# Null exps written three times by ScalarE, and other forms of normalising and copying in the second projection

## The diff under test

In the attention, ScalarE computes the exps of the null scores three times, twice straight into the 16-bit tile that is turned and once in 32 bits; GpSimd's two copies into that tile are gone, and its counts of steps fit. In the projection, the clamp of the root is gone: the reciprocal is taken at once, and its bound (1e12) is applied inside the normalising multiply. The high part of k is made by such a multiply from PSUM and no longer copied from the 32-bit k. VectorE takes the turned keys of tiles 1, 3 and 5 as well as 6 and 7, ScalarE those of 0, 2 and 4. The two last row copies of the queries go from VectorE to ScalarE.

```diff
@@
         pe.wait_ge(s["rows"], 16 * (2 if hf else 3))
         pe.wait_ge(s["q_normed"], NT)
     if n == 0 and k == 1:
-        pe.wait_ge(s["k_normed"], NT)
+        pe.wait_ge(s["k_hi"], NT)
     if n * USES + k >= 2:
         pe.wait_ge(s["use_done"], n * USES + k - 1)
@@
         if q < NT - 2:
             pe.wait_ge(s[f"rows{q // 2}"], 32)
         else:
-            pe.wait_ge(s["rows_last"], 2 * (q - NT + 3))
+            pe.wait_ge(s["rows_last"], q - NT + 3)
+            pe.wait_ge(s["rows_q"], q - NT + 3)
         end = (q + 1) * P
         for a in range(0, end, 512):
             z = min(end, a + 512)
@@
 def project_tile(nc, t, pe, hf, i, j):
     s, W = t["sems_b"][hf], HALF * DB
-    x, w, done = (("xqT", "wq", "q_normed"), ("xlT", "wk", "k_normed"), ("xlT", "wv", "v_lo"))[j]
+    x, w, done = (("xqT", "wq", "q_normed"), ("xlT", "wk", "k_hi"), ("xlT", "wv", "v_lo"))[j]
     out = (t["psM0"][:, i % 2 * W:(i % 2 + 1) * W], t["psM1"][:, i % 2 * W:(i % 2 + 1) * W], t[f"psO{i % 2}"][:])[j]
     if i >= 2:
@@
             act.wait_ge(s[n + "_turned"], k + 1)
             a.activation(t[n][:, :, k * P:(k + 1) * P], psX[j][:], ACT.Copy).then_inc(s[n + "_done"], 1)
+        def copy_query_rows(k):
+
+            act.wait_ge(s["qa_done"], k + 1)
+            cols = slice(k * P, (k + 1) * P)
+            a.activation(t["qb"][0:DB, :, cols], t["qa"][0:DB, :, cols], ACT.Copy).then_inc(s["rows_q"], 1)
+
         def take_values(i):
             act.wait_ge(s["proj"], i * 3 + 3)
             a.activation(t["v1"][:, i, :, 0:DB], ps[2][i % 2][:], ACT.Copy).then_inc(s["v_hi"], 1)
@@
                         act.wait_ge(s["summed"], (i - 2) * 2 + j + 1)
                     a.activation(sq[:, i % 2, j], ps[j][i % 2][:], ACT.Square).then_inc(s[name], 1)
-            if 3 <= i <= NT:
+            if 3 <= i <= NT and i % 2:
                 take_turned(i - 3, 1)
             if 0 < i < NT:
                 take_values(i)
@@
                 take_values(i)
             if i >= 2 and i != NT:
                 take_turned(i - 2, 0)
+            if i >= NT:
+                copy_query_rows(i - 2)
     @block.gpsimd
     def _(pool):
@@
     def _(dve):
         v = nc.vector
-        def copy_rows(of, i):
-
-            dve.wait_ge(s[of + "_done"], i + 1)
+        def copy_key_rows(i):
+
+            dve.wait_ge(s["ka_done"], i + 1)
             cols = slice(i * P, (i + 1) * P)
-            v.tensor_copy(t[{"qa": "qb", "ka": "kc"}[of]][0:DB, :, cols], t[of][0:DB, :, cols])\
+            v.tensor_copy(t["kc"][0:DB, :, cols], t["ka"][0:DB, :, cols])\
              .then_inc(s["rows_last"], 1)
+
+        def scaled_rows(to, i, j, name):
+
+            v.scalar_tensor_tensor(out=to, in0=rn[:, i % 2, j].unsqueeze(2).broadcast_to([P, HALF, DB]), scalar=1e12,
+                                   in1=ps[j][i % 2][:], op0=ALU.min, op1=ALU.mult).then_inc(s[name], 1)
         def take_turned(k):
@@
                 divide_b(nc, t, dve, 0, HALF - 1, 1)
             if i > 0:
                 split_values(i)
+            if i >= 4 and i % 2 == 0:
+                take_turned(i - 3)
             dve.wait_ge(s["rooted"], i + 1)
-            v.tensor_scalar(root[:, i % 2], root[:, i % 2], 1e-12, None, ALU.max).then_inc(s["rn"], 1)
-            dve.wait_ge(s["rn"], i * 2 + 1)
             v.reciprocal(rn[:, i % 2], root[:, i % 2]).then_inc(s["rn"], 1)
-            dve.wait_ge(s["rn"], i * 2 + 2)
+            dve.wait_ge(s["rn"], i + 1)
             for j, (to, name) in enumerate(((qn, "q_normed"), (kn, "k_normed"))):
                 if j == 0 and i >= 2:
                     dve.wait_ge(s["q_scaled"], i - 1)
                 if j == 1 and i >= 2:
                     dve.wait_ge(s["k_lo"], i - 1)
-                v.tensor_tensor(to[:, i % 2], ps[j][i % 2][:],
-                                rn[:, i % 2, j].unsqueeze(2).broadcast_to([P, HALF, DB]), ALU.mult)\
-                 .then_inc(s[name], 1)
+                scaled_rows(to[:, i % 2], i, j, name)
             dve.wait_ge(s["k_normed"], i + 1)
             if i >= 2:
                 dve.wait_ge(s["ka_turned"], i - 1)
-            v.tensor_copy(kp[:, i % 2, :, 0, :], kn[:, i % 2]).then_inc(s["k_hi"], 1)
+            scaled_rows(kp[:, i % 2, :, 0, :], i, 1, "k_hi")
             if i == 0:
                 split_values(i)
+        take_turned(NT - 3)
         take_turned(NT - 2)
         dve.wait_ge(s["q_hi"], NT)
         v.tensor_tensor(qp[:, 1, :, 1, :], qc[:, 1], qp[:, 1, :, 0, :], ALU.subtract).then_inc(s["q_lo"], 1)
-        copy_rows("qa", NT - 2)
-        copy_rows("ka", NT - 2)
+        copy_key_rows(NT - 2)
         take_max_b(nc, t, dve, hf, 0, 0)
         take_turned(NT - 1)
-        copy_rows("ka", NT - 1)
+        copy_key_rows(NT - 1)
         take_max_b(nc, t, dve, hf, 0, 1)
-        copy_rows("qa", NT - 1)
         take_max_b(nc, t, dve, hf, 0, 2)
@@
         def exp_null(n):
             act.wait_ge(s["null_sub"], n + 1)
+            w = NT * NNULL
+            for to in (turn[:, T_P1:T_P1 + w], turn[:, T_P1B:T_P1B + w]):
+                a.activation(to, nullx[:].rearrange("p t n -> p (t n)"), ACT.Exp)
             a.activation(nullp[:], nullx[:].rearrange("p t n -> p (t n)"), ACT.Exp).then_inc(s["null_exp"], 1)
         def head(n, par):
@@
         def maximum(n):
-            base = n * 6 + 1
+            base = n * 4 + 1
             step = [0]
             def run(ins):
@@
             pool.wait_ge(s["pool_chain"], base)
             if n > 0:
                 pool.wait_ge(s["null_parts"], n)
+                pool.wait_ge(s["use_done"], use(n - 1, USES - 1) + 1)
             p.tensor_tensor(nullx[:], null[:], nm[:].unsqueeze(2).broadcast_to([P, NT, NNULL]), ALU.add)\
              .then_inc(s["null_sub"], 1)
             m1, m2, m3 = (turn[:, T_M + i * NT:T_M + (i + 1) * NT] for i in range(3))
@@
             run(p.tensor_tensor(m3, rest[:], m2, ALU.subtract))
             pool.wait_ge(s["null_exp"], n + 1)
             w = NT * NNULL
-            run(p.tensor_copy(turn[:, T_P1:T_P1 + w], nullp[:]))
-            run(p.tensor_copy(turn[:, T_P1B:T_P1B + w], turn[:, T_P1:T_P1 + w]))
             p.tensor_tensor(turn[:, T_P2:T_P2 + w], nullp[:], turn[:, T_P1:T_P1 + w], ALU.subtract)\
              .then_inc(s["null_parts"], 1)
```

More of the change, by code:

```diff
@@ L1181 @@
 OUT_RING = OUT_LAG + 1
-B_SEMS = ("rows rows0 rows1 rows2 rows_last proj q_sq k_sq summed rooted rn "
+B_SEMS = ("rows_q rows rows0 rows1 rows2 rows_last proj q_sq k_sq summed rooted rn "
           "q_normed k_normed q_scaled q_hi k_hi v_hi q_lo k_lo v_lo qa_turned ka_turned qa_done "
```

## What the kernel has to compute

```python
xn = layernorm(x) * norm_g + norm_b
q = (xn @ Wq) by head;  k, v = (x @ Wkv) by head        # 16 heads of 64
k = concat([null_k, k]);  v = concat([null_v, v])       # 2 null keys per head
q = q / max(sqrt(sum(q * q)), 1e-12) * q_scale
k = k / max(sqrt(sum(k * k)), 1e-12) * k_scale
sim = q @ k.T * 8 + slope * -abs(key - query)            # causal
out = softmax(sim) @ v;  return out @ Wout
```

## Where the time went without the edit

| | |
|---|---|
| time, median of 3 | 649.47 us (648.95 to 650.32) |
| the profiled execution, its own time | 648.14 us |
| its span, slowest core | 646.3 us |
| busy in the span: PE, DVE, ACT, POOL | 532.0, 481.9, 418.4, 303.7 us |
| 285 to 335 us (mostly first projection): PE, DVE, ACT, POOL | 37.43, 42.40, 32.99, 27.70 us |
| 335 to 455 us (mostly attention): the same | 107.31, 93.53, 85.31, 63.04 us |
| 455 to 490 us (mostly second projection): the same | 24.20, 34.24, 26.42, 22.50 us |
| 490 to 605 us (mostly attention): the same | 106.19, 84.10, 83.84, 58.16 us |
| granted TensorE clock in these four | 0.84, 0.93, 0.89, 0.97 |

### One profiled run, no edit

How to read it: one execution, slowest core, us unless ns; L and a number is a source line. 1 busy time by engine, 2 the same in 40 slices (tenths; PEclk the granted TensorE clock), 3 DMA queues, 4 the chain that set the end, 5 groups by cost and what they waited for, 6 DMA issues and landing times. The chain is left out here.

```text
span 646.3 us, 15783 instructions; the slowest of 8 cores (642.1 to 646.3 us)
## 1 busy us (share of the span) xinstructions
PE 532.0 (82%) x6254; PEld 325.3 (50%) x6254; DVE 481.9 (75%) x883; ACT 418.4 (65%) x793; POOL 303.7 (47%) x413
## 2 busy tenths in 40 slices
PE   3258998889889976968767899998768899999965
PEld 2112233233223334543335788885336788888844
DVE  5597898999896016759996788877996588886474
ACT  2503788888788924536853787788783578878641
POOL 4110455455546521605743656664671356656163
PEclk9655899999999979789955999999996999999997
DMA  4584101000000038004451000002245000000610
GB/s 112 160 141 128 62 6 36 3 3 2 2 8 2 2 117 274 2 8 78 85 108 38 2 3 4 3 4 59 49 74 107 2 3 4 3 4 2 194 68 17
DMA packets 28281, 32.01 MB, mean 50 GB/s; under 512 B 6317, under 2 KB 23863, under 8 KB 27455
## 3 DMA queue, kind: packets, MB, share of 16 engines
q1 hardware_dynamic: 28209, 31.01, 19.5%
HBM read 21.63 MB, written 1.84 MB: 36 GB/s over the span
## 5 line engine op out<-in xcount | busy, mean ns | idle before, releaser
L912 ACT ACTIVATE aa_prob<-aa_psS 128x512 f32<-128x512 f32 x256 | 139.6, 596 | 55.9 <-PE aa_psS L1027 53.9
L930 DVE TENSOR_REDUCE aa_mx<-aa_psM 128x2 f32<-128x1024 f32 x128 | 148.4, 1219 | 16.3 <-PE aa_psM L1034 15.4
L1714 ACT ACTIVATE tb_hi<-b_psS 128x512 f16<-128x512 f32 x144 | 87.8, 610 | 46.5 <-PE b_psS L1609 42.1
L1299 DVE TENSOR_REDUCE tb_nm<-b_psM 128x1 f32<-128x512 f32 (+7 forms) x128 | 91.9, 751 | 21.0 <-PE b_psM L1271 14.7
L1770 POOL TENSOR_TENSOR tb_lo<-tb_full,tb_hi 128x512 f16<-128x512 f32 x64 | 73.9, 1156 | 68.8 <-ACT tb_full L1714 68.2
L1034 PE MATMUL aa_psM<-aa_k,aa_q 48*128 48x512 bf16 x256 | 77.3, 432 | 23.7 <-DVE aa_mx L930 12.2
L870 POOL TENSOR_TENSOR aa_prob<-aa_prob,aa_near 128x256 f32<-128x256 f32 x64 | 46.7, 730 | 93.2 <-ACT aa_prob L912 93.0
L1608 PE MATMUL b_psS<-tb_qa,tb_ka 128*128 128x128 f16 x576 | 89.0, 222 | 0.5 <-ACT tb_full L1714 0.3
L1609 PE MATMUL b_psS<-tb_qb,tb_kb 94*128 94x128 f16 x576 | 88.8, 222 | 0.0
L1714 ACT ACTIVATE tb_full<-b_psS 128x512 f32<-128x512 f32 x144 | 88.0, 611 | 0.0
L1027 PE MATMUL aa_psS<-aa_q,aa_k 51*128 51x512 bf16 x256 | 81.5, 397 | 4.2 <-DMA aa_q<-aa_mT 4.2
(11 more groups left out here) (255 smaller groups left out, 1097.5 us busy)
## 6 DMA issues: line engine op xcount, KB each, us to landing
tw<-in_tw_dram SPq DMA_DIRECT2D x2, 2048.0 KB, 13.7
perm<-in_perm_dram SPq DMA_DIRECT2D x1, 2048.0 KB, 11.2
tb_kb<-tb_ka SPq DMA_DIRECT2D x8, 256.0 KB, 4.9
tb_ka<-tb_ka SPq DMA_DIRECT2D x8, 256.0 KB, 3.9
tb_qa<-in_tw_dram SPq DMA_DIRECT2D x1, 2048.0 KB, 9.4
tb_ka<-in_tw_dram SPq DMA_DIRECT2D x1, 2048.0 KB, 16.6
parts<-pa_parts SPq DMA_DIRECT2D x6, 256.0 KB, 2.5
tb_qb<-tb_qa SPq DMA_DIRECT2D x6, 256.0 KB, 3.5
```

What stands on the lines that cost most here:

```text
L912: nc.scalar.activation(prob[:, kb % 4, h, half * 512:half * 512 + 512], psS[(at * 4 + 2 * half + h) % 3][:], ACT.Exp).then_inc(exp_done, 1)
L930: v.tensor_reduce(mx[:, tile % 2, :, tile // 2], psM[which][:].rearrange("p (h q) -> p h q", h=2), AX.X, ALU.max, negate=True).then_inc(us ...
L1299: ins = v.tensor_reduce(nm[:, q:q + 1], M[:, col:col + (q + 1) * P], AX.X, ALU.max, negate=True)
L1714: a.activation(to[:, r, :], psS[(par + u) % 2][:], ACT.Exp).then_inc(s["exp_done"], 1)
```

## On the chip

New time over old: 0.9722, so faster.

The changed kernel took 631.37 us (median of 4 runs, 630.38 to 633.27); the kernel before, measured beside it, took 649.61 us. The ratio is 0.9722, 95% interval 0.9702 to 0.9742: 18.2 us faster. In the profiled execution the spans of its eight cores were 624.2 to 630.0 us, before 642.1 to 646.3 us.

The account below looks back on a forecast made before the run. VectorE was taken to set the pace in the second projection, and TensorE, waiting for GpSimd's chain, to be fullest in the attention. 649.5 - 8 (projections) - 6 (attention) gave about 636 us, range 627 to 645.

Parts of the forecast that it names:

- VectorE sets the pace of the projection: Second projection: VectorE is the limiting engine, busy 34.24 of 35 us in the stretch from 455 to 490 us.
- the clamp's 0.67 us and a third of the cast's 1.00 us go: Projection tiles: clamp removed, cast replaced by a 0.65 us multiply, freeing VectorE about 1.0 us per tile, 8 us per projection.
- Clamp and cast look stretched by GpSimd: Projection tiles: VectorE's clamp (0.67 us) and cast (1.00 us) each end just after a GpSimd instruction ends.
- VectorE takes three evacuations of 1.04 us each: Projection: VectorE takes three key evacuations from ScalarE, 1.04 us each there, and gives ScalarE two small row copies.
- net 4 us per projection, 8 us for both: Both projections: gain left after the added evacuations, about 4 us each, 8 us together, if nearly full ScalarE follows.
- TensorE stops before each turn of the null tile: Attention: in-order TensorE waits for GpSimd's chain before turning the null tile, 14.2 us in 15 waits.
- GpSimd's chain becomes 0.9 us shorter: Attention: two chain links, 0.64 and 0.20 us, go away; with two semaphore hops, 0.9 us per head.
- The extra exps delay the score exps by 0.4 us: Attention: two more ScalarE exps of about 0.21 us delay the score exps by 0.4 us, which TensorE may wait for.
- net 0.3 to 0.8 us per head, I take 6 us: Attention: net gain per head, 5 to 12 us over 16 heads; 6 taken, since TensorE's wait partly passes on.
- Slower end: Attention and projection tails: TensorE loses 0.4 us more per head than gained, engines wait 1 us per tile; 653 us, chance 0.03.

## Looking back

### Why the prediction was right, and where its sizes were off

The kernel became 18.2 us faster (649.61 to 631.37 us), because two pieces of work that the rest waits for became shorter: VectorE's row of instructions per tile in the projections of the second attention (10.3 us, medians over the cores, of which 1.7 us are a stretch at half TensorE clock that only the kernel before had), and the chain on GpSimd that TensorE waits for in its heads (8.7 us). The stretch behind the heads took 1.4 us back. The prediction was 636 us: 8 us for the projections and 6 us for the attention. It had both places and both reasons right. That its 4 us per projection came out near the 4.6 and 3.9 us measured at equal clock is luck in part, as two sizes inside it missed in opposite directions.

1. *VectorE sets the pace of the projection; the clamp's 0.67 us and a third of the cast's 1.00 us go, about 1.0 us a tile, 8 us per projection.* The tile held, the 8 us did not. A tile took 5.02 us before and 3.99 us where VectorE has no added evacuation. With the clamp alone put back it took 4.71 us, with the cast alone put back 4.30 us. But from the first reciprocal of the first projection to the last, 35.2 us became 28.5 us with the evacuations left on ScalarE, 6.7 us less and not 8: the loop has seven steps from tile to tile, and in the first of them the clamp had lasted only 0.16 us, so that step gave 0.5 us.
2. *Clamp and cast look stretched by GpSimd, each ending just behind a GpSimd instruction.* For the clamp this held. It lasted 0.17 us ahead of GpSimd's first instruction, and 0.67 or 1.12 us where it started inside one, ending 0.03 us behind it. The cast ended 0.28 us behind, not just behind; that it waited is inferred, as it never ran without that instruction beside it. The multiply that replaced it reads its large operand from PSUM and takes 0.69 us beside the same instruction. The Trainium skill's page "SBUF — State Buffer", section "Who interferes with whom", says that a cast, copy or tensor_scalar in a two-port mode and a GpSimd instruction exclude each other, the second to issue waiting until the first is through; by that rule, the trace agrees (a clamp's end at 305.22 us against 305.20 us).
3. *VectorE takes three evacuations of 1.04 us each; net 4 us per projection, 8 us for both.* The sign was right, the size was off. By its own terms the net was 4.9 us (8 less 3.1), not 4. An evacuation takes VectorE 0.68 us, and two of the three fall into the loop from the first reciprocal to the last, which they lengthened by 2.1 us (30.6 against 28.5 us with them on ScalarE). That is more than their own 1.4 us: VectorE reaches the evacuation late in its row, TensorE stood still for it for 2.38 us in one tile (0.25 us with the evacuation on ScalarE), and VectorE paid by a wait of 0.35 us in the next tile. The projections gave 4.6 and 5.7 us, the second 3.9 us against the cores that had no half clock before. The move is a loss in itself: with the evacuations put back on ScalarE the median span was 623.3 us against 626.65 us, 2.6 us of it in the projections and 1.2 us behind the heads, and ScalarE, busy 19.8 of 20 us, took them within the 3.99 us per tile.
4. *TensorE stops before each turn of the null tile; GpSimd's chain becomes 0.9 us shorter.* This held. The chain went from 3.0 to 2.1 us, and TensorE's waits there from 13.9 us in 15 to 3.4 us in 4 on one core. With two dead copies put back in the chain the chain took 3.0 us and the heads 93.3 and 94.6 us as before; with the same two copies behind the chain the heads took 88.9 and 90.2 us.
5. *The extra exps delay the score exps by 0.4 us; net 0.3 to 0.8 us per head, I take 6 us.* This term was mis-sized: 8.7 us over 16 heads, 0.54 us per head. (Sixteen times 0.8 us is 12.8 us, not the 12 us of its upper end.) The price of the exps was counted as two full durations, but the three exps, 0.21 us long, start 0.105 us apart, so the two extra ones cost 0.19 us per head, and TensorE's new waits for ScalarE rose only from 0.3 to 1.9 us in eight heads. The Trainium skill's page "ScalarE: Activation LUTs", section "What ACT_TABLE_LOAD costs", says that back-to-back ACTIVATEs overlap by about 93 ns; by that rule, the trace agrees, with an overlap of 0.105 us.
6. *Slower end: exps holding the score buffers, evacuations making the engines wait for each other.* The first came only as the 1.6 us of new waits in eight heads, far less than the 5.2 us gained there. Of the second there was a part: the tiles with alternating evacuations took 4.43 to 4.60 us, the others 3.99 us. The 653 us given for this end is not added up from its terms.

What the prediction did not have is TensorE's clock: the 1.7 us in the second projection's first tile before, and the 1.4 us behind the heads after. In the two profiled executions they nearly cancel.

### What to carry to other kernels

Where one engine runs without a gap, count what each of its instructions costs beside its neighbours, not alone: a clamp of 128x16 numbers cost 0.72 us per tile, some 0.5 us of it since a GpSimd instruction ran beside it, and folding it into a multiply that reads PSUM gave all of that back (the pair of multiplies took 1.28 us with the bound and 1.29 us without). A short instruction is dear when another engine, in order, waits for the end of its chain, and free behind the end: the same two copies cost 8.8 us or nothing. Before work is moved off an engine that looks nearly full, look where it lands in the row of the engine that takes it, and who waits for it there: here ScalarE could have kept the evacuations, and on VectorE they held TensorE up.

### What the runs showed of the hardware

The stretch behind the heads has the same instructions in all kernels here, yet takes 41.3 to 44.8 us on the cores at 0.89 or more. In the profiled execution after, core 1 took 41.6 us and core 3 42.9 us, and their granted clocks differ there. Windows of core 1 (us, busy PE, PEld, DVE, ACT, POOL, granted clock, DMA share, GB/s):

```profile
590.00:600.00 10.00, 6.67 (x47) 5.17 (x46) 6.89 (x31) 3.43 (x8) 4.41 (x3) 1.00 0.41 138
600.00:610.00 10.00, 8.22 (x32) 4.94 (x31) 8.60 (x28) 6.32 (x17) 6.66 (x12) 1.00 0.00 1
610.00:620.00 10.00, 6.02 (x25) 4.73 (x26) 6.30 (x14) 2.05 (x3) 4.43 (x7) 0.83 0.01 2
```

and of core 3:

```profile
590.00:600.00 10.00, 8.09 (x50) 5.72 (x48) 7.01 (x30) 2.88 (x8) 4.41 (x3) 0.85 0.53 178
600.00:610.00 10.00, 8.04 (x29) 5.15 (x30) 7.05 (x22) 6.22 (x16) 4.93 (x9) 0.81 0.00 1
610.00:620.00 10.00, 5.97 (x18) 3.38 (x19) 7.77 (x18) 2.75 (x4) 6.16 (x10) 0.87 0.01 2
```

Core 1 had the full clock (1.00) from 590 to 610 us, core 3 a mean of 0.85 and 0.81, as its clock was at 0.5 (1.2 GHz) from 597.1 to 603.8 us. Seven of eight cores before were in the shorter form (41.3 to 41.6 us), seven of eight after in the longer one (42.8 to 43.2 us). What tips a core into one or the other was not tried. The kernel with the clamp put back is longer still, 43.9 us on a core with the full clock to 606.8 us: there four normalising instructions of VectorE (tensor_scalar) with GpSimd at work beside them lasted 2.06 us together, against 1.21 us on core 1 of the changed kernel. Whether that is all of it was not tried either.

In the profiled execution with the clamp put back, eight heads took 97.5 us on core 0 at a granted clock of 0.81, and 90.7 us on core 2 at 1.00. Whether the clamp has a part in that stays open.
